# Macaron layer (MoE FFN, attention, MoE FFN): six weight groups of 512 columns, plain fp32 attention, and the second FFN's transposed input taken from a centred output projection

## The diff under test

- The 32 experts are no longer cut by expert but by width: six groups, each with 16 columns of every expert, so a half product has 512 columns instead of 384 and a unit's transposed hidden rows make four blocks of 128 instead of three. There are 12 units in the first FFN and 6 in the second. A weight chunk has 1024 columns a partition instead of 768.
- The gate and up products of the first group in the first FFN (two units) take the loaded fp32 weights and an fp32 copy of the transposed rows directly. The low and high halves of that group's two gate and up chunks are made later, for the second FFN.
- All low halves are made by GpSimd, each in two operations of 512 columns.
- The router's logits, Q, K, V, the scores and P V are plain fp32 products, without split operands. P is transposed and copied once.
- The P V of the other 128 rows accumulates in a PSUM bank. The own rows' P V, scaled by GpSimd, is added there by a product with the identity, and VectorE normalises out of that bank.
- The transposed input of the second FFN is a product of Wo with each row's mean taken off and the transposed attention output, on top of the transposed, centred x + bo. The statistics of x are still computed for the scale.
- The routing weight is multiplied into the up half in PSUM for most units, and into the hidden rows for five.
- The step lists are new: the own Q, K and scores come after the last units of the first FFN. There are 27 fill products where there were 52.

```diff
-EG = 4
-G = E // EG
-HC = 2 * 2 * F
-FC = EG * F // P
-CHUNK = KC * HC
+G = 6
+EF = F // G
+GF = E * EF
+HF = GF // 2
+FC = GF // P
+CHUNK = KC * 2 * HF
 PARTS = 3
 CHUNKS = G * PARTS
 HR = 8
 GU_BANKS = 3
 HB = 4
-QW = 64
-K1 = 3 * D + 1
-VC = 3 * D + 1
+QW = 32
...
+VC = D + 1
+PH = H * VC // 2
...
+TANH_UNITS = [0, 1, 9, 10, 11, 12]
+PLAIN_GROUPS = [0]
+
+WEIGHED = {"D": [1, 0], "P": [2, 12, 13]}
+APART = WEIGHED["D"] + WEIGHED["P"]
+FILLS = [1, 3, 2, 15, 2, 4]
...
-            raw_qvk = sb("raw_qvk", [P, KC, QVK], f32, loading)
-        w_lo, wqvk_lo = sb("w_lo", [P, CHUNKS, CHUNK], f32r), sb("wqvk_lo", [P, KC, QVK], f32r)
-        w_hi, wqvk_hi = sb("w_hi", [P, CHUNKS, CHUNK], f32r), sb("wqvk_hi", [P, KC, QVK], f32r)
-        h = sb("h", [P, HR, EG * F], f32)
+        w_lo = sb("w_lo", [P, CHUNKS, CHUNK], f32r)
+        w_hi = sb("w_hi", [P, CHUNKS, CHUNK], f32r)
...
+        ks = sb("ks", [P, 2, P], f32)
+        k_const_sb = sb("k_const_sb", [P, 1], f32)
+        v1 = sb("v1", [P, 2, VC], f32)
         neg_max, shift, factor = sb("neg_max", [P, 2, H], f32), sb("shift", [P, H], f32), sb("factor", [P, H], f32)
-        weighted, sums = sb("weighted", [P, 2, H, D], f32), sb("sums", [P, 2, H], f32)
-        rsum = sb("rsum", [P, H], f32)
+        probs, pt = sb("probs", [P, 2, HB, P], f32), sb("pt", [P, 2, HB * P], f32)
...
+PE_STEPS = steps("""
+    XT 0, FL 0, XT 1, FL 1, GU 0 0, RL 0, GU 0 1, GU 1 0, R2a 0, GU 1 1, GU 2 0, R2b 0 0, GU 2 1, R2b 0 1, GU 3 0, FL 2, GU 3
+    1, GU 4 0, FL 3, GU 4 1, GU 5 0, TR 0, GU 5 1, GU 6 0, TR 1, GU 6 1, DN 0, TR 2, DN 1, TR 3, DN 2, TR 4, DN 3, GU 7 0, TR
+    5, DN 4, GU 7 1, TR 6, DN 5, GU 8 0, DN 6, TR 7, GU 8 1, GU 9 0, GU 9 1, TR 8, GU 10 0, GU 10 1, GU 11 0, GU 11 1, TR 9,
+    DN 7, DN 8, TR 10, DN 9, TR 11, DN 10, XT 2, DN 11, QV 0, KT 0, QT 0, FL 4, XT 3, SC 0 0, SC 0 1, KT 1, PT 0 0, SC 0 2, SC
+    1 0, PT 0 1, SC 1 2, SC 0 3, PT 0 2, SC 1 1, SC 1 3, PT 0 3, PV 0 0, PV 0 1, PV 0 2, PT 1 0, PV 0 3, PT 1 1, PV 1 0, PT 1
+    2, PV 1 1, OA 0, PT 1 3, PV 1 2, AT 0, PV 1 3, OA 1, OW 0, XB 0, AT 1, XO 0, OW 1, XO 1, FL 5, RL 1, GU 12 0, GU 12 1, R2a
+    1, GU 13 0, R2b 1 0, GU 13 1, GU 14 0, GU 14 1, GU 15 0, GU 15 1, TR 12, GU 16 0, GU 16 1, TR 13, DN 12, GU 17 0, TR 14,
+    GU 17 1, DN 13, TR 15, DN 14, TR 16, DN 15, TR 17, DN 16, DN 17""")
...
+POOL_STEPS = steps("""
+    PADS 0, ATC 0, LNp 0, LNp 1, CONST 0, WL 1 0, WL 1 1, WL 2 0, WL 2 1, WL 3 0, WL 2 2, CW 2, WL 3 1, WL 0 2, WL 3 2, WL 1
+    2, WL 4 0, WL 4 1, WL 5 0, WL 5 1, WL 5 2, WL 4 2, WL 0 0, WL 0 1, XB 0, LNp 2, LNp 3, CS 0, CS 1, CM 0, CM 1, LNp 4, CW
+    12, CW 13""")
...
+                    g, p = step[1:]
+                    c = PARTS * g + p
+                    pool.wait_ge(w_hi_ready, HI_ORDER.index((g, p)) + 1)
+                    if g in PLAIN_GROUPS and p < 2:
+                        pool.wait_ge(gu_done, 2 * UNITS.index((OTHER, g)) + 2)
+                    for k in range(2):
+                        cols = slice(k * CHUNK // 2, (k + 1) * CHUNK // 2)
+                        ins = V.tensor_tensor(w_lo[:, c, cols], raw[:, c, cols], w_hi[:, c, cols].bitcast(f32), ALU.subtract)
+                    ins.then_inc(w_by_pool, 1)
...
-                    c = n
-                    drained(pool, step)
-                    V.tensor_tensor(p_lo[:, c % 2, :], p_all[:, c % 2, :], p_hi[:, c % 2, :], ALU.subtract).then_inc(own_p_ready, 1)
...
+                    V.tensor_tensor(weighted[:, heads, :], weighted[:, heads, :],
+                                    factor[:, heads, None].to_broadcast([P, 2 * HB, VC]), ALU.mult).then_inc(own_scaled, 1)
...
+                        act.wait_ge(xo_done, 1)
+                        copy(xf[:, t].rearrange("p k n -> p (k n)"), xo_bank[:, 0:C]).then_inc(xf_ready, 1)
...
-                    if t == OWN:
-                        copy(p_all[:, c % 2, :], job_bank(step)[:])
-                    copy(p_hi[:, c % 2, :], job_bank(step)[:]).then_inc(drained_sem(step) if t == OWN else hi_copied, 1)
+                    p_free(act, t, c)
+                    copy(pt[:, c % 2, :], job_bank(step)[:]).then_inc(drained_sem(step), 1)
                 elif name == "CM":
...
+                elif name == "UC":
+                    u, a = step[1:]
+                    i = 2 * u + a
+                    t, g = UNITS[u]
+
+                    dve.wait_ge(gate_done, i + 1)
+                    dve.wait_ge(cw_ready, router_of(u) + 1)
+                    up = by_expert(gu_banks[i % GU_BANKS][:, HF:2 * HF], E // 2)
+                    experts = slice(a * E // 2, (a + 1) * E // 2)
+                    note(V.tensor_tensor(up, up, cw[:, t, experts, None].to_broadcast([P, E // 2, EF]), ALU.mult))
...
+                elif name == "XC":
+                    dve.wait_ge(bo_added, 1)
+                    link(V.bn_stats(stats[:, 2, :], x_bo[:]))
+                    link(V.bn_aggr(mv[:, 2, :], stats[:, 2, :]))
+                    V.tensor_scalar(x_boc[:], x_bo[:], mv[:, 2, 0:1], None, ALU.subtract).then_inc(x_boc_ready, 1)
+                elif name == "WOC":
+                    dve.wait_ge(wo_loaded, 16)
+                    link(V.tensor_reduce(wo_sum[:], wo_sb[:], AX, ALU.add))
+                    V.scalar_tensor_tensor(woc[:], wo_sum[:, :, None].to_broadcast([P, KC, C]), -1.0 / C, wo_sb[:], ALU.mult, ALU.add).then_inc(woc_ready, 1)
...
-                    V.tensor_reduce(weighted[:, t, heads, :], from_bank[:, :, 0:3 * D].rearrange("p a (m d) -> p a d m", m=3), AX, ALU.add)
-                    V.tensor_copy(sums[:, t, heads], from_bank[:, :, 3 * D]).then_inc(drained_sem(step), 1)
+                    V.tensor_copy(weighted[:, HB * c:HB * (c + 1), :].rearrange("p a d -> p (a d)"), job_bank(step)[:, 0:HB * VC]).then_inc(drained_sem(step), 1)
...
-                    V.tensor_tensor(rsum[:, heads], sums[:, OWN, heads], sums[:, OTHER, heads], ALU.add)
-                    link(V.tensor_tensor(weighted[:, OTHER, heads, :], weighted[:, OTHER, heads, :], weighted[:, OWN, heads, :], ALU.add))
-                    link(V.reciprocal(rsum[:, heads], rsum[:, heads]))
-                    V.tensor_tensor(attn[:, n * P:(n + 1) * P].rearrange("p (h d) -> p h d", d=D), weighted[:, OTHER, heads, :],
+                    joined = other_bank(n)[:, 0:PH].rearrange("p (h d) -> p h d", d=VC)
+                    link(V.reciprocal(rsum[:, heads], joined[:, :, D]))
+                    V.tensor_tensor(attn[:, n * P:(n + 1) * P].rearrange("p (h d) -> p h d", d=D), joined[:, :, 0:D],
...
+                    if plain(u):
+                        pe.wait_ge(xf_ready, t + 1)
+                        pe.wait_ge(raw_loaded[LOADS.index((g, a))], 16)
+                        for k in range(KC):
+                            ins = mm(dst[:], xf[:, t, k], gu_w(raw, g, a, k), k == 0, k == KC - 1)
+                    else:
+                        split_ready(pe, g, a)
+                        if u >= FIRST:
+                            pe.wait_ge(xt_hi_ready, 1)
+                        else:
+                            drained(pe, ("XT", t))
...
-                        mm(dst[:, a * VC:(a + 1) * VC], p_hi[:, c % 2, a * P:(a + 1) * P], v3[:, t, :], True, False)
-                        ins = mm(dst[:, a * VC:(a + 1) * VC], p_lo[:, c % 2, a * P:(a + 1) * P], v3[:, t, :], False, True)
-                    ins.then_inc(job_filled, 1)
+                        ins = mm(dst[:, a * VC:(a + 1) * VC], pt[:, c % 2, a * P:(a + 1) * P], v1[:, t, :], a == 0 and (t == OWN or c % 2 == 0), True,
+                                 skip_group_check=True)
+                    ins.then_inc(job_filled if t == OWN else pv_done, 1)
+                elif name == "OA":
+                    pe.wait_ge(own_scaled, n + 1)
+                    heads = slice(2 * HB * n, 2 * HB * (n + 1))
+                    mm(other_bank(n)[:, 0:PH], ident[:], weighted[:, heads, :].rearrange("p h d -> p (h d)"), False, True,
+                       skip_group_check=True).then_inc(own_joined, 1)
...
+                elif name == "XB":
+                    pe.wait_ge(x_boc_ready, 1)
+                    pe.wait_ge(spare_drained, 3)
+                    for k in range(KC):
+                        mm(xo_bank[:, k * P:(k + 1) * P], x_boc[:, k * P:(k + 1) * P], ident[:], k == 0, False, skip_group_check=True)
+                elif name == "XO":
+                    drained(pe, ("AT", n))
+                    pe.wait_ge(woc_ready, 1)
+                    for k in range(KC):
+                        ins = mm(xo_bank[:, k * P:(k + 1) * P], woc[:, n, k * P:(k + 1) * P], attn_t[:, n * P:(n + 1) * P], False, n == KC - 1,
+                                 skip_group_check=True)
+                    if n == KC - 1:
+                        ins.then_inc(xo_done, 1)
```

More of the change, by code:

```diff
@@ L74 @@
[L74 to L77, removed]
@@ L105, with own_bank @@
+    12, CW 13""")
 JOBS = ("XT", "RL", "R2a", "R2b", "QV", "KT", "QT", "SC", "PT", "PV", "AT")
 JOB_BANKS = 3
-def takes_spare(step):
```

(170 more changed lines are left out.)

546 lines of the change are left out of this document (200 added, 346 removed).

## The program it belongs to

```python
x = x + 0.5 * ffn(layernorm(x))          # x is 4 x 256 x 256, fp32
x = x + attention(layernorm(x))
x = x + 0.5 * ffn(layernorm(x))

def attention(x):                        # 16 heads of 16, one shared K and V head
    q, k, v = (x @ Wq).reshape(B, T, 16, 16), x @ Wk, x @ Wv
    p = softmax(causal(einsum("bihd,bjd->bhij", q, k) / 4))
    return einsum("bhij,bjd->bihd", p, v).reshape(B, T, 256) @ Wo + bo

def ffn(x):                              # 32 experts of width 96
    probs = softmax(x @ gate_w.T)
    w, idx = top_k(probs, 8); w = w / sum(w)
    # each of slots 4..7 moves to the most similar of slots 0..3 where sim >= 0.5
    combine = sum over slots of one_hot(new_idx) * w
    y = 0
    for e in range(32):                  # every expert is computed for every row
        g, u = split(x @ gate_up[e].T)
        y = y + (silu(g) * u) @ down[e].T * combine[:, e]
    return y
```

## The kernel as it stood

| | before |
|---|---|
| measured | 147.41 us, median of 3 (147.01 to 156.28) |
| span of the profiled execution, slowest core | 145.3 us (cores 144.1 to 145.3) |
| PE busy | 127.5 us (88%) |
| DVE busy | 92.0 us (63%) |
| ACT busy | 72.1 us (50%) |
| POOL busy | 50.2 us (35%) |
| chain that ended last, by engine | PE 65%, DVE 20%, issue 6%, ACT 4%, DMA 2% |
| HBM read | 10.55 MB |

### Its profile

The page is one execution under the profiler, slowest core; times in us unless marked ns, Lnnn a source line. Parts: engine busy times, 40 slices in busy tenths (PEclk is TensorE's granted clock), DMA queues, the critical chain, the costliest instruction groups (busy, mean ns, idle before and its releaser), DMA issues.

```text
span 145.3 us, 2467 instructions; the slowest of 8 cores (144.1 to 145.3 us)
## 1 busy us (share of the span) xinstructions
PE 127.5 (88%) x829; PEld 110.3 (76%) x829; DVE 92.0 (63%) x252; ACT 72.1 (50%) x166; POOL 50.2 (35%) x66
## 2 busy tenths in 40 slices
PE   0499997759989999999999985999877999999982
PEld 0239766659889999899998954967543989899982
DVE  0366999996698338957664355147755679848541
ACT  3236795386557525343255986338611554333420
POOL 6124298429995905930020064204400200000020
PEclk9999999999999999999999998555799999999999
DMA  3999999999200000000000000000000000000001
GB/s 67 260 287 291 279 351 308 300 364 332 74 0 7 0 0 0 0 5 0 2 0 0 5 0 0 2 0 5 0 0 0 2 5 0 0 0 0 5 0 36
DMA packets 4812, 10.84 MB, mean 75 GB/s; under 512 B 960, under 2 KB 1472, under 8 KB 4800
## 3 DMA queue, kind: packets, MB, share of 16 engines
q1 hardware_dynamic: 4800, 10.69, 23.5%
HBM read 10.55 MB, written 0.13 MB: 74 GB/s over the span
## 4 chain that ended last, share of the span: by engine, by line
PE 65%; DVE 20%; issue 6%; ACT 4%; DMA 2%; POOL 1%; DVEq 0%; ACTq 0%
PE gu L738 27%; PE dn L738 20%; PE job L738 7%; PE tr L834 6%; DVE w_lo L651 3%; PE job L898 2%; DVE ht_lo L679 2%; DMA x<-x_in 2%; ACT ht_hi L416 2%; PE job L778 1%; DVE h L288 1%; DVE slot L606 1%; DVE prod L612 1%; DVE cand L618 1%; PE tr L738 1%
## 5 line engine op out<-in xcount | busy, mean ns | idle before, releaser
L738 PE MATMUL gu<-w_hi,xt_hi 128*128 128x384 f32 x96 | 34.5, 360 | 4.0 <-DVE h L670 1.5
L376 POOL TENSOR_TENSOR w_lo<-raw,w_hi 128x768 fp32r<-128x768 f32 x15 | 30.1, 2031 | 13.0 <-ACT w_hi L416 13.0
L738 PE MATMUL gu<-w_lo,xt_hi 128*128 128x384 f32 x96 | 32.3, 337 | 0.0
L738 PE MATMUL gu<-w_hi,xt_lo 128*128 128x384 f32 x96 | 24.8, 339 | 0.0
L416 ACT ACTIVATE ht_hi<-tr 128x384 fp32r<-128x384 f32 x24 | 11.8, 491 | 22.6 <-PE tr L834 22.6
L738 PEld LDWEIGHTS gu<-w_hi,xt_hi 128*128 128x128 f32 x96 | 18.1, 188 | 5.2 <-issue 4.9
L679 DVE TENSOR_TENSOR ht_lo<-tr,ht_hi 128x384 fp32r<-128x384 f32 x24 | 13.3, 555 | 12.9 <-ACT ht_hi L416 12.8
L416 ACT ACTIVATE w_hi<-raw 128x768 fp32r<-128x768 f32 x24 | 19.7, 839 | 1.4 <-DMA raw<-weights 1.4
L738 PE MATMUL dn<-w_hi,ht_hi 128*128 128x256 f32 x72 | 19.2, 296 | 0.0
L738 PEld LDWEIGHTS gu<-w_lo,xt_hi 128*128 128x128 f32 x96 | 18.1, 189 | 0.0
L738 PE MATMUL dn<-w_lo,ht_hi 128*128 128x256 f32 x72 | 18.0, 280 | 0.0
(11 more groups left out here) (156 smaller groups left out, 201.8 us busy)
## 6 DMA issues: line engine op xcount, KB each, us to landing
raw<-weights SPq DMA_DIRECT2D x24, 384.0 KB, 11.0
raw_qvk<-qvk_w SPq DMA_DIRECT2D x1, 400.0 KB, 11.5
x<-x_in SPq DMA_DIRECT2D x2, 128.0 KB, 4.5
wo_sb<-wo SPq DMA_DIRECT2D x1, 256.0 KB, 13.4
bo_sb<-bo SPq DMA_DIRECT2D x1, 128.0 KB, 14.4
out_x<-x SPq DMA_DIRECT2D x1, 128.0 KB, 1.7
sim_bd<-sim SPq DMA_DIRECT2D x4, 4.0 KB, 5.1
gate_raw<-gate_t SPq DMA_DIRECT2D x1, 32.0 KB, 6.0
```

What stands on the lines that cost most here:

```text
L376: V.tensor_tensor(w_lo[:, c, :], raw[:, c, :], w_hi[:, c, :].bitcast(f32), ALU.subtract)\
L738: return nc.tensor.matmul(out_, lhs, rhs, start=start, stop=stop, **kw)
```

## Expected

TensorE was taken to bound both FFNs. From 147.4 us: first FFN -4, attention -6, hand-over -2, softmax close -1, longer last unit +1, giving 135.4; predicted 135 us, 8 times in 10 between 128 and 143.

## Measured

The kernel now needs 12.9% more time.

The changed kernel takes 166.18 us (median of 4, 165.68 to 166.26) against 147.36 us: the ratio is 1.129, with a 95% interval of 1.127 to 1.131. It is 18.8 us slower where 12 us less were forecast. In some executions one die of the chip shows a lower granted clock than the other and the time is some per cent longer; where a kernel had both kinds, the ratio or time given is that of the executions with both dies alike.

A forecast was written before the change was run, and what follows sets the result against it.

The forecast's parts named there:

- FFN columns are kept, so their 76 us stay: Both FFNs: TensorE bounds them and the change keeps 165,888 columns each, so roughly 76 us of products stay.
- the price of plain fp32, four passes for three: First FFN: plain fp32 needs four passes where the split needs three, so two units in fp32 add about 2 us.
- The 1 us for a longer last unit: End of the kernel: a longer last unit gives back about 1 us of the savings.
- The first FFN gives 4 us: First FFN: products start near 7.5 us instead of 11.58, the router ends earlier; 4 us less, net of fp32 passes.
- The last low half that the first FFN needs comes near 54 us, mostly ahead of its use: GpSimd in the first FFN: 18 low halves of 1024 columns at 2.7 us each, the last needed near 54 us.
- The attention gives 6 us: Attention: each block loses a split and a PSUM read-out, against lost overlap and more fp32 passes; net 6 us less.
- The slower side: Attention: fp32 scores and P V at half clock cost 16 us unhidden, ending near 151 us; chance of slower 0.06.
- The hand-over gives 2 us: Projection to next FFN's product: the centred product replaces 3.4 us of statistics, transpose and copy with about 1.5; 2 us less.
- The 1 us for a shorter close of the softmax: Attention: the shorter close of the softmax gives 1 us less.

## Looking back

### Why the prediction was wrong

The prediction was 135 us (128 to 143), from savings at the start, in the attention and at the hand-over to the second FFN. Measured were 166.18 us against 147.36.

**The main cause.** The scores and P V became plain fp32 products, and TensorE became the bound of the attention just where its clock is low. A block's scores for the other rows took 2.00 us in eight matmul instructions (two for each fp32 product) where the kernel before took 1.04 in four, both at clock 0.50; a block's P V took 1.52 to 1.88 us where eight instructions with 16-bit operands had taken 0.45. That is 2.0 to 2.4 us more in a block and, if all eight blocks lose alike, 16 to 19 us. With the operands of these two products alone rounded to 16 bits, everything else as changed, the kernel took 149.5 us instead of 166.2: 16.7 of the 18.8 us lost. With the clock held near 1.00 by 68 more fill products, the fp32 kernel took 161.8 us including about 15 us of fills, so that the low clock costs it an estimated 17 to 19 us. The two prices are not to be added, since each contains the other: the passes are this dear because the clock is at 0.50, and the clock stays there for 40 us instead of 13 because the list of narrow fp32 products is that long: with 16-bit operands it was back at 113 us and not at 130. At the full clock the attention would take about 29 to 30.5 us (an estimate, 45.5 measured less 15 to 16.4 of fills), still no less than the 28.1 us before the change.

**The clock.** The clock was at 1.00 when the first FFN ended, fell to 0.50 at 89 to 90 us and came back at 130, with TensorE's row at 8.00 of 8 us busy in that stretch. What ran ahead of the fall were scores of 17 rows, each block behind one mask product of 512 columns, transposes of 128 columns and the projection of K; what ran ahead of the return were the output projection and the centred product, 128 deep and 128 to 256 columns wide. A full busy row is thus no sign of a clock that holds. Which property of the list brings the fall, no run isolates. The Trainium skill, in "TensorE: Matmul & The Clock Gate", section "What's actually happening", has the clock set by how busy TensorE has been and puts the default at the lower level: activity releases it. The two levels, 0.50 and 1.00, are those of this trace, and the runs with fills agree: the same fp32 list with four wide products behind each block had a mean clock of 0.989 to 1.000.

**Step by step.**

- *FFN columns are kept, so their 76 us stay.* Right: from the second FFN's first product to the end it is 32.9 us after and 33.4 before, and a down product of 12 took 1.43 us against 1.05 for 9. So was the price of plain fp32, four passes for three: two half products of the first FFN in fp32 took 3.68 us, two split ones 2.77. The 1 us for a longer last unit did not show: the second FFN took 0.5 us less.
- *The first FFN gives 4 us.* Wrong. It ended at 83.4 us, 0.5 us earlier than before, though Q, K, two blocks of own scores and one transpose of them, 4.3 us of TensorE (0.76 + 0.62 + 0.87 + 0.83 + 0.82 + 0.44 on the old chain), had moved behind it. The first fp32 product started at 9.39 us, not 7.5: the first chunk of weights, now 512 KB, landed at 7.98 us and its high half (1.06 us) stood ahead of the copy of x on ScalarE. It ran at half rate, 3.78 us for one half product against 3.68 us for two right after, though the profile's row gives the clock as 1.00 there too. And the router did not end earlier though VectorE was free of low halves: its weights came at 34.2 us against 31.8. Three VectorE steps on 32 or fewer elements, which took 1.05 to 1.28 us beside GpSimd's subtractions, account for 3 us; the same steps took 0.16 to 0.19 us before, where GpSimd stood idle at that moment. With GpSimd copying instead of subtracting, its instructions half as long, the weights came at 32.4 us, but the first FFN ended no earlier; the centring of Wo now took 3.92 us instead of 1.42, which ate the gain at least in part. Moving that centring to the end of the first FFN did not end the FFN earlier either. What sets its end was not isolated further.
- *The last low half that the first FFN needs comes near 54 us, mostly ahead of its use.* The size of one was right (1.33 us for 512 columns, 2.7 a chunk). The last needed came later, near 61.6 us (an estimate: seven subtractions ran from 57.90 to 66.69 us, and the last four are for the second FFN), but GpSimd is not among what TensorE waits for.
- *The attention gives 6 us.* This is the step that failed: it took 20.1 us more (48.2 against 28.1). The forecast took the removed splits and read-outs as a gain and the fp32 passes as a small cost against them. Those passes at clock 0.50 were the main cost, 16.7 us of the time. The gain is not seen either: with 16-bit operands and the clock nearly held by 34 more fills the attention took 28.8 us. What the removed steps were worth, against own scores that no longer run under the last FFN units, no run isolates.
- *The slower side: about 1 us more in each of eight blocks, 16 us at half clock, 151 us in all.* This was the mechanism, given 6 chances in 100, and its 16 us were right (16.7 measured). Its price of 2 us a block at half clock is the low end of the 2.0 to 2.4 measured. The total was short because it was set on top of 12 us of net savings, of which next to nothing came. The chances were wrong as well: the windows before already showed clock 0.54 in the attention, and the change took the fills in and around it from 20 to 6.
- *The hand-over gives 2 us.* Wrong at this clock: from the end of the second transpose of the attention output to the second FFN's first product it is 3.96 us after and 3.77 before. Near the full clock, in the run with 68 more fills, it was 2.9 us (124.19 to 127.10), a gain of 0.9. The 1 us for a shorter close of the softmax lies inside the attention's 20.1 us and was not measured by itself.

### What to carry to other kernels

Trading VectorE and ScalarE work for passes on TensorE pays only where TensorE has room at the clock that it is granted there: price every pass at the level of that stretch, and do not count on a narrow product to be cheap: one of 17 columns took three quarters of the time of one of 128 (0.19 and 0.25 us an instruction at clock 0.50). When a change takes fills or wide products out of a stretch and puts narrow ones in, ask first whether the clock comes back. Work given to GpSimd is not free for VectorE: look at what its smallest steps take beside it.

### What the runs showed of the hardware

- An fp32 weight load of 128x128 costs more at the lower clock: 331 ns in the group below (the changed kernel's attention, 90 to 128 us), 192 ns for the loads of the same product at 1.00, in the kernel with four more fills a block. A P V instruction has only 17 columns to stream, yet takes 0.19 us at 0.50 and 0.10 at 1.00 (1.52 and 0.80 us for eight), where a score instruction of 128 columns takes 0.25 and 0.14 (2.00 and 1.08 us for eight). So the columns are not its price; that the weight load is, is likely but no run isolates it.

```profile
L683 PEld LDWEIGHTS job<-v,pt 128*128 128x128 f32 x32 | 7.2, 331 | 1.8 <-issue 0.9 <-DVE weighted L667 0.9
```

- The filling that holds the clock depends on the list: two wide products behind each block nearly held it with one-pass products (0.976 to 1.000) and not with fp32 ones (0.871 to 0.927), and there two cores of eight lost it from 88 us on and the other six between 99 and 108 us. Two fills a block made the fp32 kernel 9 us slower, by these two cores, and four made it 4 us faster.
- A small VectorE step can take many times its own length beside GpSimd. In the router of the changed kernel, beside GpSimd's subtractions, two two-operand steps took 1.05 and 1.20 us and a one-operand one 1.28, while the reduction ahead of them took 0.18; beside GpSimd's one-operand copies the centring of Wo took 3.92 us, and 0.69 us where GpSimd was idle. The Trainium skill, in "GPSIMD Engine Reference", section "Specifications", says that GpSimd shares its SBUF interfaces with VectorE, and that VectorE instructions with two SBUF inputs or in a two-port mode contend with it. The two-operand steps agree; in which mode the one-operand one ran, the trace does not show. The router's steps took up to the length of one GpSimd instruction. The centring of Wo that took 3.92 us ended 0.54 us after a run of copies without a gap (41.72 to 47.94 us); beside subtractions that followed each other without a gap as well it took 1.42, and what makes the difference is open.
